# Loading a dense adjacency matrix in bands of 32 whole rows, with matmul passes of 256 rows

**Trace summary.** One profiled execution on the slowest core, in us unless ns is written; L12 is line 12 of the kernel. 1 busy time (PEld: TensorE's weight loads), 2 busy tenths in 40 slices (PEclk: granted clock), 3 DMA queues, 4 the chain that ended last, 5 costly groups with the idle time before them and its releaser, 6 DMA issues.

```text
span 779.6 us, 7328 instructions
## 1 busy us (share of the span) xinstructions
PE 570.3 (73%) x2368; PEld 205.3 (26%) x2368; DVE 608.6 (78%) x435; ACT 23.1 (3%) x57; POOL 48.8 (6%) x90
## 2 busy tenths in 40 slices
PE   2957677868768786876887677687768778777755
PEld 2712222313213231321323122232222223222221
DVE  1657787887888788888888888887888888788665
ACT  1400000000000000000000000000000000000000
POOL 0000010010101001010000101001010100101002
PEclk9989989979898998989979988998997889998968
DMA  9999999999999999999999999999999999999990
GB/s 308 319 301 350 360 361 363 369 370 368 372 369 370 370 370 371 369 371 370 369 372 368 370 368 369 368 367 369 367 369 369 369 371 368 369 366 334 285 282 26
DMA packets 159406, 272.88 MB, mean 350 GB/s; under 512 B 9152, under 2 KB 33856, under 8 KB 159264
## 3 DMA queue, kind: packets, MB, share of 16 engines
q1 hardware_dynamic: 79360, 136.46, 51.9%
q10 hardware_dynamic: 79312, 134.27, 50.9%
q0 software_dynamic: 720, 1.97, 0.7%
HBM read 270.57 MB, written 2.10 MB: 350 GB/s over the span
## 4 chain that ended last, share of the span: by engine, by line
DMA 69%; DVE 14%; issue 8%; ACTq 6%; PE 2%; ACT 1%; DVEq 0%; POOLq 0%; POOL 0%
DMA raw<-in_adj_dram 69%; DVE trn L369 11%; ACTq L152 3%; DVE trn L354 2%; ACTq L159 2%; PE h_ps L248 1%; PE acc L236 1%; PE rows_ps L273 0%; PE acc L261 0%; ACT x_t L198 0%; DVEq L364 0%; ACT sum_t L212 0%; DVE sum_t L323 0%; ACT L198 0%; ACTq L191 0%
## 5 line engine op out<-in xcount | busy, mean ns | idle before, releaser
L369 DVE STREAM_TRANSPOSE trn<-raw 128x2048 f32<-128x2048 f32 x244 | 549.6, 2290 | 146.3 <-DMA raw<-in_adj_dram 146.3
L261 PE MATMUL acc<-trn,h 128*64 128x512 f32 x2048 | 519.4, 665 | 176.7 <-DVE trn L369 171.4
L261 PEld LDWEIGHTS acc<-trn,h 128*64 128x64 f32 x2048 | 157.0, 152 | 527.3 <-issue 306.9
L413 POOL TENSOR_TENSOR var_eps<-moments,eps 128x4 f32<-128x4 f32 x16 | 3.1, 191 | 715.0 <-DVE moments L339 715.0
L273 PE MATMUL rows_ps<-fold,sum_t 128*128 128x64 f32 x128 | 33.3, 406 | 12.0 <-DVE sum_t L323 12.0
L273 PEld LDWEIGHTS rows_ps<-fold,sum_t 128*128 128x128 f32 x128 | 31.1, 327 | 25.2 <-DVE sum_t L323 13.8
L212 ACT ACTIVATE sum_t<-acc,bias_col 128x512 f32<-128x512 f32 x16 | 11.0, 688 | 725.8 <-PE acc L261 349.2
L354 DVE STREAM_TRANSPOSE trn<-raw 128x2048 f32<-128x2048 f32 (+1 forms) x13 | 27.1, 2123 | 3.2 <-DMA raw<-in_adj_dram 3.2
L323 DVE TENSOR_TENSOR sum_t<-sum_t,x_t 64x256 f32<-64x256 f32 x32 | 12.8, 401 | 14.4 <-ACT sum_t L212 14.2
L236 PE MATMUL acc<-ident,trn 128*64 128x128 f32 x128 | 11.0, 344 | 13.9 <-DMA trn<-in_x_dram 9.4
L415 POOL TENSOR_TENSOR rstd<-var_eps,minus_half 128x4 f32<-128x4 f32 x16 | 16.6, 1040 | 1.3
(11 more groups left out here) (16 smaller groups left out, 4.2 us busy)
## 6 DMA issues: line engine op xcount, KB each, us to landing
raw<-in_adj_dram SPq DMA_DIRECT2D x244, 512.0 KB, 13.4
raw<-in_adj_dram ACTq DMA_DIRECT2D x244, 512.0 KB, 14.0
raw<-in_adj_dram SPq DMA_DIRECT2D x22, 256.0 KB, 10.5
raw<-in_adj_dram ACTq DMA_DIRECT2D x22, 256.0 KB, 10.7
trn<-in_x_dram SPq DMA_DIRECT2D x1, 2048.0 KB, 8.4
out_dram<-normed POOLq DMA_DIRECT2D x15, 128.0 KB, 5.6
raw<-in_adj_dram SPq DMA_DIRECT2D x4, 128.0 KB, 8.6
raw<-in_adj_dram ACTq DMA_DIRECT2D x4, 128.0 KB, 8.0
```

The costliest lines, as they stand in the source:

```text
L261: last = nc.tensor.matmul(acc[parity][e * F:(e + 1) * F, :], h[:, chunk, :], trn[:, k % TRN, c, :, :].rearrange("p s q -> p (s q)"), start ...
L369: nc.vector.transpose(trn[:, k % TRN, c:c + HC, g * US:(g + 1) * US, :], raw[:, u % RAW, :].rearrange("p (s c r) -> p c s r", s=US, r=SQ)[ ...
```

**Starting point.**

| What | Value |
| --- | --- |
| Time, median of 3 runs | 786.88 us (784.59 to 790.08) |
| Span of the profiled execution | 779.6 us |
| DMA moved | 272.88 MB, mean 350 GB/s |
| DMA rate in the first three of 40 slices | 308, 319, 301 GB/s |
| DMA rate in slices 37 to 39 | 334, 285, 282 GB/s |
| PE, DVE, ACT, POOL busy | 73%, 78%, 3%, 6% |
| Chain that ended last | DMA 69%, DVE 14%, issue 8%, ACTq 6%, PE 2% |

**Computes.**

```python
h = x @ W
s = x + adj @ h + b
m = mean(s, axis=-1); v = mean((s - m) ** 2, axis=-1)
out = (s - m) / sqrt(v + 1e-5)
```

**Patch.**

`adj` is loaded in units of 32 whole rows: each of four DMAs of a unit takes 32 rows of one column quadrant, a contiguous run of 8 KB for every partition. A unit is 1 MB, there are 16 for a block, and `raw` still has four slots, so that it is half as large. One transpose of 2048 elements per partition turns a unit, and `trn` holds two halves of 256 rows by all 64 chunks. TensorE makes one pass of 64 chunks over 256 rows when the eight units of a half are turned, and folds the block before ahead of the first pass instead of after the second piece. ScalarE leaves the sum of the block before after it has issued unit 5 of 16. GpSimd adds `x`, except in the last block. SyncE issues all four quadrants of the first block, and the small parts of the last block are gone.

```diff
-    TRN = 2
-    PARTS = 4
+    HALF = ROWS // 2
+    UNITS = HALF // SQ
+    UPB = 2 * UNITS
...
-        raw = sb("raw", [P, RAW, US * WIDTH])
-        trn = sb("trn", [P, TRN, CPP, SUB, SQ])
+        raw = sb("raw", [P, RAW, QUAD])
+        trn = sb("trn", [P, 2, CHUNKS, UNITS, SQ])
...
-        adj_v = adj.rearrange("(b g s q) (a k w) -> b a k g q s w", g=2, s=US, q=SQ, a=NQ, k=PIECES)
-        adj_parts = adj.rearrange("(b s q) (a j w) -> b a j q s w", s=SUB, q=SQ, a=NQ, w=PC * SQ)
+        adj_v = adj.rearrange("(b u q) (a w) -> b u a q w", u=UPB, q=SQ, a=NQ)
...
         def load_unit(eng, b, u, quadrants):
             if not (isinstance(b, int) and b == 0 and u < RAW):
-                eng.wait_ge(half_ready, (b * UNITS + u - RAW + 1) * 2)
+                eng.wait_ge(unit_turned, b * UPB + u - RAW + 1)
             for a in quadrants:
...
+                eng.dma_start(raw[a * SQ:(a + 1) * SQ, u % RAW, :],
+                              adj_v[b, u, a]).then_inc(unit_landed[u % RAW], 16)
...
             def body(b, parity, peeled):
-                for u in range(UNITS):
-                    load_unit(sp, b, u, (0, 1))
+                first = peeled and parity == 0
+                for u in range(UPB):
+                    load_unit(sp, b, u, (0, 2, 1, 3) if first else (0, 1))
...
             def body(b, parity, peeled):
-                for u in range(UNITS):
-                    if not (peeled and parity == 0 and u < RAW):
-                        load_unit(act, b, u, (2, 3))
-                    if u == 6 and not (peeled and parity == 0):
+                first = peeled and parity == 0
+                if first:
+                    return
+                for u in range(UPB):
+                    load_unit(act, b, u, (2, 3))
+                    if u == 5:
                         evacuate(b - 1, 1 - parity)
...
+            def multiply(parity, half):
+                for c in range(CHUNKS):
+                    e = c % 2
+                    last = nc.tensor.matmul(
+                        acc[parity][e * F:(e + 1) * F, half * HALF:(half + 1) * HALF], h[:, c, :],
+                        trn[:, half, c, :, :].rearrange("p s q -> p (s q)"),
+                        start=(c < 2), stop=(c >= CHUNKS - 2))
                 return last
...
+                if not first:
+                    to_rows(b - 1, 1 - parity, peeled)
                 if not peeled:
                     pe.wait_ge(sum_left, b - 1)
...
+                for half in range(2):
+                    pe.wait_ge(unit_turned, b * UPB + (half + 1) * UNITS)
+                    multiply(parity, half).then_inc(half_used, 1)
...
+        def add_x(eng, b, parity):
+            eng.wait_ge(sum_left, b + 1)
+            for e in range(2):
+                at = slice(e * F, (e + 1) * F)
+                part = sum_t[at, parity, :].rearrange("k (v e r) -> k e v r", e=2, r=SQ)[:, e]
+                last = eng.tensor_tensor(part, part, x_t_blocks[at, b % BPQ, b // BPQ], ALU.add)
+                last.then_inc(sum_ready, 1)
...
+                for u in range(UPB):
+                    half, s = u // UNITS, u % UNITS
+                    dve.wait_ge(unit_landed[u % RAW], (b * (UPB // RAW) + u // RAW + 1) * 16 * NQ)
+                    if s == 0:
+                        if not first:
+                            dve.wait_ge(half_used, b * 2 + half - 1)
+                        elif half == 1:
+                            dve.wait_ge(x_transposed, GROUPS)
+                    nc.vector.transpose(
+                        trn[:, half, :, s, :],
+                        raw[:, u % RAW, :].rearrange("p (c r) -> p c r", r=SQ)).then_inc(unit_turned, 1)
...
                 for parity in range(2):
+                    add_x(pool, i * 2 + parity, parity)
                     normalise(i * 2 + parity, parity, False)
```

More of the change, by code:

```diff
@@ L28, in gnn_residual_layernorm @@
     BLOCKS = N // ROWS
-    SUB = ROWS // SQ
+    HALF = ROWS // 2
+    UNITS = HALF // SQ
+    UPB = 2 * UNITS
     TILES = ROWS // P
[L31 to L36, removed]
-    RAW = 4
-    TRN = 2
-    PARTS = 4
-    PC = CPP // PARTS
-    LOTS = {k: [(part, 0, SUB) for part in range(PARTS)] for k in range(1, PIECES)}
-    LOTS[PIECES - 1][-1:] = [(PARTS - 1, 0, US), (PARTS - 1, US, SUB)]
+    RAW = 4
     XP = N // P
-    XB = ROWS // XP
     BPQ = BLOCKS // NQ
@@ L49, in gnn_residual_layernorm @@
     EPS = 1e-5
-    assert UNITS % RAW == 0 and PIECES % TRN == 0 and XP == 2 * SQ and CHUNKS == XP
+    LAST = BLOCKS - 1
+    assert UPB % RAW == 0 and XP == 2 * SQ and CHUNKS == XP
     ctx = ExitStack()
@@ L61, in sem @@
             return ctx.enter_context(nc.semaphore(name))
-        raw = sb("raw", [P, RAW, US * WIDTH])
-        trn = sb("trn", [P, TRN, CPP, SUB, SQ])
+        raw = sb("raw", [P, RAW, QUAD])
+        trn = sb("trn", [P, 2, CHUNKS, UNITS, SQ])
         h = sb("h", [P, CHUNKS, F])
-        x_sb = trn[:, TRN - 1, HC:CPP, :, :].rearrange("p c s q -> p (c s q)").rearrange(
+        x_sb = trn[:, 1, 0:CHUNKS * F // HALF, :, :].rearrange("p c s q -> p (c s q)").rearrange(
             "p (m k) -> p m k", k=F)
@@ L96, in gnn_residual_layernorm @@
         unit_landed = [sem(f"unit_landed{i}") for i in range(RAW)]
-        lot_landed = {k: [sem(f"lot_landed{k}_{i}") for i in range(len(LOTS[k]))] for k in LOTS}
+        unit_turned = sem("unit_turned")
+        half_used = sem("half_used")
         consts_zeroed = sem("consts_zeroed")
@@ L103, in gnn_residual_layernorm @@
         h_ready = sem("h_ready")
-        half_ready = sem("half_ready")
-        half_used = sem("half_used")
         sum_left = sem("sum_left")
@@ L116, in gnn_residual_layernorm @@
         stored = [sem(f"stored{i}") for i in range(2)]
-        adj_v = adj.rearrange("(b g s q) (a k w) -> b a k g q s w", g=2, s=US, q=SQ, a=NQ, k=PIECES)
-        adj_parts = adj.rearrange("(b s q) (a j w) -> b a j q s w", s=SUB, q=SQ, a=NQ, w=PC * SQ)
+        adj_v = adj.rearrange("(b u q) (a w) -> b u a q w", u=UPB, q=SQ, a=NQ)
+        x_t_blocks = x_t[:, :, :, :].rearrange("k (b v) a r -> k b a v r", b=BPQ)
         out_v = out.rearrange("(b p t) k -> b p t k", b=BLOCKS, t=TILES)
-        x_t_blocks = x_t[:, :, :, :].rearrange("k (b v) a r -> k b a v r", b=BPQ)
-        LAST = BLOCKS - 1
         block = ctx.enter_context(nc.Block())
@@ L135, in over_blocks @@
                 body(b, b % 2, False)
-        def in_parts(b, k):
-            return isinstance(b, int) and b == LAST and k in LOTS
         def load_unit(eng, b, u, quadrants):
             if not (isinstance(b, int) and b == 0 and u < RAW):
-                eng.wait_ge(half_ready, (b * UNITS + u - RAW + 1) * 2)
+                eng.wait_ge(unit_turned, b * UPB + u - RAW + 1)
             for a in quadrants:
[L150 to L168, removed]
+                eng.dma_start(raw[a * SQ:(a + 1) * SQ, u % RAW, :],
+                              adj_v[b, u, a]).then_inc(unit_landed[u % RAW], 16)
         @block.sync
@@ L192, in _ @@
             act.dma_start(bias_col[0:F, :], bias.rearrange("(f a) -> f a", a=1)).then_inc(bias_landed, 16)
-            for u in range(RAW):
-                load_unit(act, 0, u, (2, 3))
             for g in range(GROUPS):
@@ L208, in evacuate @@
             def evacuate(b, parity):
-                act.wait_ge(half_used, (b + 1) * PIECES * 2)
+                act.wait_ge(half_used, (b + 1) * 2)
                 nc.scalar.activation(sum_t[:, parity, :], acc[parity][:, :], ACT.Identity,
@@ L253, in _ @@
             pe.wait_ge(h_ready, GROUPS)
[L255 to L263, removed]
+            def multiply(parity, half):
[5 more added lines that the diff above has]
+                        start=(c < 2), stop=(c >= CHUNKS - 2))
                 return last
             def to_rows(b, parity, zeroth):
-                pe.wait_ge(sum_ready, b + 1)
+                pe.wait_ge(sum_ready, (b + 1) * 2)
                 if not zeroth:
@@ L316, in _ @@
         def _(dve):
[L317 to L324, removed]
             def row_stats(b, zeroth):
@@ L343, in body @@
                 first = peeled and parity == 0
[L344 to L372, removed]
@@ L373, in body @@
                     if not first:
-                        if u == 3:
-                            add_x(b - 1, 1 - parity)
-                        elif u == 5:
+                        if u == 9:
                             row_stats(b - 1, peeled)
-                        elif u == 6:
+                        elif u == 10:
                             row_moments(b - 1)
             over_blocks(ENG.DVE, body)
-            add_x(LAST, LAST % 2)
+            add_x(dve, LAST, LAST % 2)
             row_stats(LAST, False)
@@ L427, in _ @@
             for b in (0, 1):
+                add_x(pool, b, b)
                 normalise(b, b, True)
@@ L430, in _ @@
                 for parity in range(2):
+                    add_x(pool, i * 2 + parity, parity)
```

(1 more changed line is left out.)

**After the run.** Slower: a run takes 32.5% more time than it did.

The changed kernel takes 1049.71 us, the median of four runs (1042.65 to 1084.89); the kernel before takes 788.48 us in the same comparison. The ratio is 1.3245 (95% interval 1.313 to 1.336): a third slower. The profiled execution has a span of 1040.9 us, against 779.6. Some executions of a kernel here take a few per cent longer than its others; the ratios leave those out, the medians do not.

What follows compares the result with a forecast made beforehand. Loads of adj were taken to bound the kernel before. Its profiled span of 779.6 us, - 28 (blocks) - 14 (last block) - 4 (start) + 8 (tail), gives 742; timed runs stand 7 above: 749 us, range 718 to 788.

Steps and rivals of the forecast that it cites:

- A packet of 8 KB at about 330 ns, 410 GB/s, and so 2 us less for a block: Loads of adj: a straight line through 512 B and 2 KB packet times; a block falls from 45.3 to 43.3 us.
- the term of -28 us for 14 blocks: Steady-state loads of adj: 2 us saved in each of 14 blocks by packets growing from 2 KB to 8 KB.
- ScalarE stops at unit 5: Second pass of the previous block: ScalarE's stop holds half of further loads; if weight loads show, kernel about 830 us.
- the way to slower: ScalarE's stop with unhidden weight loads: pass 23 us, block about 49, kernel about 830 us; slower in all 0.13.
- The last block and the start, -14 and -4: Last block's small pieces, at 284 instead of 370 GB/s, go: 14 us saved; the slow start perhaps 4 more.
- The tail, +8: After the last transpose: a 256-row pass of about 15.5 us against 2 now, shorter transpose backlog returns 5: +8 us.
- VectorE and GpSimd: In a block: VectorE's 38 us leave little below 42; GpSimd's addition takes 1 us from VectorE, off the path.

**Why the prediction was wrong.**

749 us were forecast, 718 to 788 with 0.13 for slower; 1049.71 were measured. The main cause is the rate of the loads: in the middle of the kernel the DMA moves 273 GB/s instead of 370, and a block takes 61.8 us instead of 45.7. It comes from packets of 8 KB in loads that each reach only 32 partitions, and from a wait of ScalarE that holds half of the loads back. The kernel before had 32 partitions for each load too, with packets of 2 KB. With the runs cut into 2 KB again the kernel took 945.6 us, with the wait moved 981.57, with both 850.87. With 8 KB packets kept, the wait moved and one load over all 128 partitions for each unit, it took 711.71 us at 422 GB/s (in that run the matrix is permuted, and the loads are also 1 MB instead of 256 KB).

- **A packet of 8 KB at about 330 ns, 410 GB/s, and so 2 us less for a block.** This step failed: the term of -28 us for 14 blocks came out near +225. It drew a straight line through 35 ns for 512 B and 94 ns for 2 KB and took packet time for a matter of size alone. (16 packets of 8 KB in 330 ns are 397 GB/s; 410 needs engines that overlap their packets a little.) The changed kernel measured 488 ns in the mean, and 620 where only one queue had work. The line itself is not bad: with 128 partitions for each load the packets took 309 ns. What it left out is where they land. While one queue alone writes one half of the partitions, its 16 engines run at half that speed, which reads as two engines sharing one way into 64 partitions. Two queues that write opposite halves have all 128 partitions between them, but with long packets they got only 280 to 289 GB/s even with ScalarE's stop out of the way; cutting the same runs into 2 KB, with the loads and their partitions unchanged, gave 104 us back. Unevenly used halves are not the reason: where 7 to 9 of the 16 packets in flight wrote the same half (counted in the order of the loads, an estimate), a packet of the changed kernel still took 467 to 471 ns. That an engine stays longer in one place with a long packet, and so meets another there more often, fits this and is argued, not shown: no trace tells which engine wrote which partition.

  The Trainium skill, "SBUF — State Buffer", section "Door 1: The DMA port swizzle", states that DMA bandwidth depends on how many of 16 ports the partitions reach, and that partitions 0 to 63 reach the same eight as 0 to 31. By that rule a lone queue on 64 partitions has half of the ports; the trace agrees, 205 GB/s against 419 for a lone queue over all 128. The Trainium skill, "DMA: Bandwidth & Descriptors", section "Rules for kernel authors", advises one 128-partition transfer over transfers to disjoint halves, and the run with 422 GB/s agrees; but the kernel before, with loads of 32 partitions on two queues in opposite halves and packets of 2 KB, moved 370.

- **ScalarE stops at unit 5.** There it waits for the pass of the block before, to leave its sum. The prediction named this as the way to slower, but tied it to weight loads that do not hide behind 256 columns and a pass of 23 us. The weight loads did hide: a pass took 16.4 us, near the 15.5 forecast. The stop cost without them. ScalarE reaches the stop when two units of the new block are turned, long before a pass of 16 us can end, and holds half of every further load meanwhile. With the sum left after unit 9 alone, the kernel took 981.57 us, 68 less. The mechanism was seen; its condition was wrong: the wait costs with a pass of 16.4 us already.

- **The last block and the start, -14 and -4.** The last block's small pieces went, but its 8 KB runs moved no faster (257, 270 and 255 GB/s in slices 36 to 38 of 40) than the 284 before, so that the 14 us did not come. In the first block SyncE alone loads at 250 GB/s, against 301 to 319 in the first slices before, so the start cost time.

- **The tail, +8.** From the end of the last transpose to the end of the span the changed kernel takes 26 us, 16 of them a full pass behind the last transpose; before it was 11.5. From the end of the last packet of adj it is 29 us against 18, 11 more where 8 were forecast. The mechanism was right, the size a few microseconds short.

- **VectorE and GpSimd.** Right: 38 us of VectorE in a block, GpSimd's addition 1.5 us and off the path (POOL has 0% of the chain). VectorE would have come close to bounding a block at fast loads: at 422 GB/s a block took about 40 us, the time of its 16.8 MB at that rate, and VectorE was busy for 111 of 120 us.

Of the 261 us, cutting the runs into 2 KB and moving ScalarE's stop together returned 199 (850.87 us). Some 60 us remain. The load rate of 338 GB/s that is still under 370, the slow first block and the longer tail are there to explain them; they were not tried one by one.

**What to carry to other kernels.**

Before making packets longer, ask how many partitions one load reaches and what the other queue writes at the same time: here 32 partitions for each load made a kernel with 8 KB packets slower than one with 2 KB packets (1049.71 against 945.6 us), and loads of 1 MB over all 128 partitions made 8 KB packets the fastest (422 GB/s). A full DMA share is no sign that the DMA is at its best; compare the time of one packet with the best that the same trace shows for its bytes (488 ns for 8 KB of adj beside 611 ns for 16 KB of x). And an engine that issues loads should reach a wait for another engine's result only when that result is already there, counted from its own issue order.

**What the runs showed of the hardware.**

- With packets of 8 KB, one queue that writes 64 partitions moved about 205 GB/s, and 250 where its loads of 32 partitions went to the two halves in turn; one queue with loads of 1 MB over all 128 moved 419.
- With 32-partition loads on two queues, opposite halves: 370 GB/s with 2 KB packets in loads of 512 KB, 338 with 2 KB packets in loads of 256 KB, 280 to 289 with 8 KB packets.
- With both queues dealt so that they write the same half, a single run took 63 us more than the median of the changed kernel, and the rate stayed between 231 and 251 GB/s, or between 253 and 303, for a hundred microseconds and more at a time.
- A pitch of 32 KB between runs of 8 KB in the source cost nothing (487 against 488 ns for a packet).
